# Graph attention with two masks per unit: the order of VectorE's mask writes is changed

### What does this kernel compute?

```
feat = (h @ W).reshape(N, H, D)
el, er = sum(feat * al), sum(feat * ar)          # one number per node and head
e   = leaky_relu(el[src] + er[dst], 0.2)
ex  = exp(e - segment_max(e, dst)[dst])
den = segment_sum(ex, dst)
out = segment_sum(ex / den[dst] * feat[src], dst)
```

### Which lines change?

In the loop over the units, DVE's order was: the first mask of unit u, the second mask of unit u-1, a closing step if there is one. Now it is: the first mask of unit u, the closing step, the second mask of unit u. The loop ends one turn earlier, since no second mask is left over.

```diff
-            for u in range(ITEMS * NU + 1):
+            for u in range(ITEMS * NU):
                 n, q = divmod(u, NU)
-                if n < ITEMS:
-                    positive(n, q)
-                if u >= 1:
-                    negative(*divmod(u - 1, NU))
-                if n < ITEMS:
-                    if n >= 1:
-                        {4: add_middle, 5: add_low, 6: scale}.get(q, lambda n: None)(n - 1)
-                    if n >= 2:
-                        {0: both, 1: invert, 2: divide, 3: add}.get(q, lambda n: None)(n - 2)
+                positive(n, q)
+
+                if n >= 1:
+                    {4: add_middle, 5: add_low, 6: scale}.get(q, lambda n: None)(n - 1)
+                if n >= 2:
+                    {0: both, 1: invert, 2: divide, 3: add}.get(q, lambda n: None)(n - 2)
+                negative(n, q)
```

### Where does the old version spend its time?

How to read it: one execution, slowest core, us unless ns; L and a number is a source line. 1 busy time by engine, 2 the same in 40 slices (tenths; PEclk the granted TensorE clock), 3 DMA queues, 4 the chain that set the end, 5 groups by cost and what they waited for, 6 DMA issues and landing times. The chain is left out here.

```text
span 4545.7 us, 75516 instructions
## 1 busy us (share of the span) xinstructions
PE 2685.0 (59%) x26874; PEld 2340.9 (51%) x26874; DVE 3300.6 (73%) x5736; ACT 2467.8 (54%) x4691; POOL 1503.4 (33%) x1226
## 2 busy tenths in 40 slices
PE   1222222058810566663499874889848888639997
PEld 1112111034410334343499874878838888538887
DVE  5999665044310677776899987879978889679997
ACT  1223221020011444442699976879948889569997
POOL 2778888866667777760000000000000000100000
PEclk9999999989955666667699997999979999869999
DMA  7223222246301222220121111121102121012111
GB/s 276 33 33 49 33 33 0 0 114 164 90 19 26 51 49 51 49 42 6 39 74 42 56 34 39 45 69 36 56 5 75 44 64 56 10 39 72 43 56 59
DMA packets 330176, 242.37 MB, mean 53 GB/s; under 512 B 86728, under 2 KB 318410, under 8 KB 328906
## 3 DMA queue, kind: packets, MB, share of 16 engines
q1 hardware_dynamic: 243060, 185.47, 14.0%
q0 software_dynamic: 82304, 29.95, 6.9%
q10 hardware_dynamic: 4566, 23.91, 1.3%
HBM read 211.56 MB, written 27.68 MB: 53 GB/s over the span
## 5 line engine op out<-in xcount | busy, mean ns | idle before, releaser
L442 POOL DMA_INDIRECT table<-adj_value,adj_cell x392 | 622.0, 1587 | 219.8 <-issue 217.3
L1432 PE MATMUL g1a_ps<-g_parts,g1a_pos 128*128 128x195 bf16 x2500 | 438.8, 250 | 117.1 <-DVE g1a_side L1544 116.2
L955 POOL DMA_INDIRECT l_row<-node_rows,l_rec x416 | 461.7, 1110 | 133.0 <-issue 126.2
L1432 PE MATMUL g2a_ps<-g_parts,g2a_pos 128*128 128x195 bf16 x2500 | 434.7, 249 | 112.4 <-DVE g2a_side L1544 112.3
L1432 PE MATMUL g3a_ps<-g_parts,g3a_pos 128*128 128x195 bf16 x2500 | 431.7, 248 | 106.8 <-DVE g3a_side L1544 105.7
L1432 PE MATMUL g0a_ps<-g_parts,g0a_pos 128*128 128x195 bf16 x2500 | 431.5, 248 | 106.1 <-DVE g0a_side L1544 105.2
L673 DVE TENSOR_SCALAR_CACHE_REDUCE adj_same<-adj_rows,adj_key 128x1792 bf16<-128x1792 f32 (+1 forms) x392 | 448.7, 1209 | 60.1 <-DMA adj_rows<-key_rows 49.4
L498 PE MATMUL adj_ps<-adj_pair,adj_same 128*128 128x2 bf16 x2940 | 132.7, 165 | 573.6 <-DVE adj_same L673 508.8
L969 PE MATMUL l_ps<-l_value,l_hot 128*128 128x260 f32 x832 | 350.1, 584 | 179.9 <-issue 94.6
L1459 ACT ACTIVATE g1a_side<-g1a_er,g_elb 128x512 f16<-128x512 f32 (+1 forms) x700 | 407.8, 663 | 75.1 <-PE g1a_ps L1434 70.7
L1434 PE MATMUL g1a_ps<-g_parts,g1a_side 128*128 128x195 bf16 x2500 | 438.6, 250 | 6.5 <-issue 6.5
(11 more groups left out here) (382 smaller groups left out, 6422.1 us busy)
## 6 DMA issues: line engine op xcount, KB each, us to landing
gcn_cols<-table SPq DMA_DIRECT2D x24, 1600.0 KB, 8.4
adj_rows<-key_rows SPq DMA_DIRECT2D x28, 896.0 KB
table<-zeros ACTq DMA_DIRECT2D x8, 2512.5 KB, 27.1
g0a_cols<-table SPq DMA_DIRECT2D x8, 1024.0 KB, 5.4
g1a_cols<-table SPq DMA_DIRECT2D x8, 1024.0 KB, 5.4
g2a_cols<-table SPq DMA_DIRECT2D x8, 1024.0 KB, 5.9
g3a_cols<-table SPq DMA_DIRECT2D x8, 1024.0 KB, 5.4
l_row<-node_rows,l_rec POOLq DMA_INDIRECT x416, 2.6
```

The lines of the kernel that those rows point to most:

```text
L442: pool.indirect_dma_start(out=table.rearrange("(w o) -> w o", o=1), out_offset=bass.IndirectOffsetOnAxis(cell[:, u, k:k + 1], 0), in_=valu ...
L955: pool.indirect_dma_start(out=row[:, u, k, :], out_offset=None, in_=node_rows, in_offset=bass.IndirectOffsetOnAxis(rec[:, j, 0:1].bitcast( ...
L1432: pe.matmul(bank[:, 0:HW], pos[:, slot, b - b0, j * P:(j + 1) * P], parts[:, b, 0, k, :], start=(b == 0), stop=False, skip_group_check=True)
```

### How long did it take before?

| What | Value |
|---|---|
| time of the profiled execution | 4547.51 us |
| its span in the trace | 4545.7 us |
| around the span | 1.8 us |
| g0a, first to last `side` instruction of ACT | 2214.3 to 2693.1 us |
| g1a | 2799.6 to 3308.6 us |
| g2a | 3414.5 to 3907.5 us |
| g3a | 4040.3 to 4520.7 us |
| DVE busy over the span | 3300.6 us (73%) |
| PE busy | 2685.0 us (59%) |
| ACT busy | 2467.8 us (54%) |

### Did it help?

Faster: a run takes 3.0% less time than it did.

The changed kernel takes 4406.93 us (median of four runs, 4405.97 to 4408.0), the kernel before 4540.37 beside it: a ratio of 0.9703 with a 95% interval of 0.9687 to 0.972, 133 us less. Forecast were 4422.5 us in a range of 4395 to 4480, so the direction and the mechanism held, and the gain came out 16 us larger than the sum.

The account below looks back on a forecast made before the run. Waits on late second masks were taken to bound the items, no engine being full. Gains 66.6 (wide) + 45.1 (narrow) + 7.6 (start) - 1.7 (bare pairs) = 117.6 us, off 4540.1, gave 4422.5 us; range 4395 to 4480.

Parts of the forecast that it names:

- The two chains go: Wide and narrow items: the wait loops through late second masks shorten from 18.68 to 16.7 and 14.93 to 12.9 us.
- Then DVE sets the wide item and ACT the narrow one: With the wait loops gone, the busiest engine bounds each item: DVE 17.57 us wide, ACT 13.90 us narrow.
- 64 x 1.04 and 48 x 0.94: Gain over four layers: 64 wide items from 18.61 to 17.57 (66.6 us), 48 narrow from 14.84 to 13.90 (45.1 us).
- -18: Lower bound on the item terms: instruction tails of 0.08 us at two DVE waits per item vanish, giving 4404 us.
- The start, 7.6: At each layer's start the first unit's second mask follows sooner, so PE starts 1.9 us earlier: 7.6 us in four layers.
- The bare pair, 0.12, and 1.7 for g2a: A second mask directly behind its first costs 0.12 us; 14 such pairs in layer g2a's wide items lose 1.7 us.
- PE's loop: Rivals where PE's loop turns: more stalls, up to 4582 us (slower, 0.05), or stalls shrink, 4370 to 4404 (0.08).
- The loop over the slots, 8.3 against 10.0: Four mask slots: one wide slot's way takes 8.3 us against 10.0 available, so the slots do not bind.
- Half of it: Rival: the three engines wait for each other in turn, each item keeps half its idle time, 4479 us; chance 0.20.

Follow-up runs that it names:

- e2: New order in the 16 wide items of each layer only, old order in the narrow ones, against the kernel before: 4463.72 us, ratio 0.981.
- e5: New order with PE's loop written out, plus one unused 128x256 DVE addition per wide item: 4379.55 us, 17 more than without the addition.
- e6: Old order with PE's loop written out, plus the same unused DVE addition per wide item: 4510.86 us, 8.5 more than without the addition.
- e1: The changed kernel with the closing step moved behind the second mask, so a unit's two masks follow directly: 4480.28 us, ratio 0.9841 to the kernel before.
- e4: The kernel before (old order) with PE's loop over the chunks written out, so PE never branches back inside a layer: 4502.38 us.
- e3: The changed kernel (new order) with PE's loop over the chunks written out: 4362.16 us, ratio 0.9583 to the kernel before.
- e7: New order with PE's loop written out, three mask slots in place of four: 4536.93 us.
- e8: Old order with PE's loop written out, three mask slots in place of four: 5200.68 us.

### Why was the prediction right, and where the sum was off?

- **The two chains go.** Right: neither the pair of waits of the earlier trace rows nor the chain of the earlier trace rows is left, and both item terms are real on their own (e2).
- **Then DVE sets the wide item and ACT the narrow one.** Right for the wide item: the chain after the change stays on DVE, and an addition on DVE costs its length in the new order and half of it in the old one (e5, e6). For the narrow one it is read from the trace and not tested by more work for ACT: the chain stays on ACT, which never pauses, while DVE waits for it now and then and would take 13.46 without a wait. DVE is close behind: with seven bare pairs per item (e1) the narrow items take 14.33, and DVE sets them too.
- **64 x 1.04 and 48 x 0.94.** This is the step that was mis-sized. It took the busy times of the earlier trace rows for what the engines have to do, 17.57 and 13.90. Measured are 17.40 (69.61 for four) and, where ACT has no pause, 13.68, as in four narrow items of g0a:

```profile
2594.50:2649.22 54.72, 52.61 (x600) 50.10 (x601) 54.05 (x89) 54.72 (x105) 0.00 (x0) 1.00 0.19 56
```

  That makes 64 x 1.21 = 77 and 48 x 1.16 = 56 (e2 shows 1.15), so 21 us more. Busy time counts an instruction to the end of its tail; where the next one follows without a wait it starts 0.08 to 0.1 before that end. Each wait that goes takes a tail with it, two of DVE in a wide item, two of ACT in a narrow one. The prediction had such tails as a bound alone: its -18 is 0.16 for each of the 112 items, read from DVE's waits, and the measured time lies near that end, 4404.
- **The start, 7.6.** 6.9 measured.
- **The bare pair, 0.12, and 1.7 for g2a.** The price is right: 1.27 at g0a's first unit (2217.12 to 2218.39) and 1.25 in e1. The term is not: it came off items of 17.57, but g2a's items lack the closing step at unit 3 altogether. DVE has less to do there, and with the bare pair they take 17.26. So the 1.7 doesn't come and 16 x 0.14 = 2.2 us are gained, 3.9 together. The page "VectorE: DVE Perf Modes" of the Trainium skill (The DRAIN you can't avoid) has no extra cost for a semaphore between chained operations; e1 shows 0.11 to 0.13 for each and 73 us in all, so the measurement decides against it here.
- **PE's loop.** Neither rival came: the turns cost 44.9 us before (e4) and 44.6 after (e3). Within that, g1a's three turns cost some 5 us less together, and g2a's third one some 5 more. The page "Runtime: NRT & Kernel Launch" of the Trainium skill (Instruction fetch mechanics) says that a taken branch to a target outside the loaded pages stalls; e3 agrees in that the stalls go with the branch. Why g0a's and g3a's turns are free is open: no run here separates the place of the code from the rest.
- **The loop over the slots, 8.3 against 10.0.** Right in its outcome, but a lower bound: used to size three slots (e7), the same sum came out 67 to 117 us too low.
- **Half of it.** It did not come: three engines within 3% of each other share four slots almost without loss; the wide item takes 17.40, which is DVE's row of instructions without a wait.

Together: 21.4 of items, 3.9 of g2a, 0.5 of turns, less 0.7 of the start and 2.7 outside the layers, on 117.6, is 140.0, against 140.7 between the spans.

### What carries over to other kernels?

When a producer's two steps for one unit stand around the first step of the next unit, the consumer waits for that next unit too, and the buffers behave as if there were one fewer (here three as two, e8); following the chain of waits once around an item shows it, and the length of the item is its sum. After such a wait goes, the next floor is the bounding engine's row from start to start, which is a little less than its busy time in a profile with waits. A small independent step between two dependent instructions of one engine is worth keeping there: it hides the wait that a bare pair shows.

### What was not expected of the hardware?

The stalls where PE's loop turns cost 45 us in this kernel and vanish when the loop is written out (e3), though the layers that stall run the same loop as those that do not. The kernel before took 4540 us in two sessions and 4555 in another, where its executions lay near 4548 and 4555.5; its profiled one took 4547.5. The steps are some 7.5 us, which is what one stalling turn cost in g2a before the change. That the number of stalling turns differs between executions would fit, but only the profiled ones were seen, so it is not shown.
